# Attention inside a four-layer kernel: three tiles masked over 1920 columns, and one more quarter of the transposes on VectorE in every second pair of units

## The chip, the cores and the metric

The kernel runs on one core of a Trainium2 chip. The metric is device time in microseconds (us), from launch to end on that core; the median of three runs stands for a kernel. A single profiled execution gives the trace. In the trace, PE is TensorE's matmul side and PEld its weight load, DVE is VectorE, ACT is ScalarE, POOL is GpSimd, and SP is the engine that issues DMAs. A number such as L1306 is a line of the kernel.

## What is computed

The program chains four small networks over x of shape 2 x 2048 x 512. The change lies in the second, an attention block with 16 heads of 32 columns, a bias per score and a mask:

```python
q = (x @ Wq + bq).reshape(B, S, N_HEAD, HEAD_DIM).transpose(0, 2, 1, 3)
...
scores = jnp.einsum('bhqd,bhkd->bhqk', q / math.sqrt(HEAD_DIM), k)
scores = scores + attention_bias
scores = jnp.where(src_mask, -jnp.inf, scores.astype(jnp.float32))
probs = jax.nn.softmax(scores, axis=-1).astype(v.dtype)
ctx = jnp.einsum('bhqk,bhkd->bhqd', probs, v)
```

Here B is 2 and S is 2048. The bias alone is 2 x 16 x 2048 x 2048 f32. The embedding stage ahead of it makes q, k, v and a bf16 mask (0 or -1e38). The stage behind it is the feed-forward network with the last two layers.

## The kernel before

**Units and pairs.** A unit is 128 queries of one head against all 2048 keys. There are 2 x 16 x 16 = 512 units, worked off as 256 pairs. Pair p holds the even unit u = 2p and the odd unit u+1. Below, E0 to E3 are the four quarters (512 keys each) of the even unit of a pair and O0 to O3 those of its odd unit.

**One unit's way.** SP loads its bias tile (1 MB) into one of 8 buffers `at_tiles`. GpSimd adds the mask to the first 1792 columns (L1169; for the first three units L674, which runs at the end of the embedding stage). TensorE makes the scores in two halves of 1024 keys in the PSUM tensor `at_ps_s` (L1186), and adds the mask of the last 256 columns by a matmul with a bf16 identity (L1192). VectorE adds scores and bias tile half by half and keeps the row's extreme value in `at_rmin` (`scores`, L1306; each is a long instruction and a short read of the accumulator). ScalarE takes the exponential of the whole unit in place (`exp`, L1259). TensorE transposes the result, four blocks of 128 x 128 to a quarter (L1205), into one of three PSUM banks `at_ps_p`. A quarter is evicted to `at_prob_t` by ScalarE (`take`, L1267) or VectorE (`take`, L1315). TensorE multiplies a pair's eight quarters with v (`pv`, L1222, 64 records in the trace). VectorE copies the four partial sums out (`parts`, L1330), TensorE adds them (L1228), and VectorE scales the result (`context`, L1321 and L1324).

**Who evicts what.** Of each pair VectorE evicts E3 and O0; ScalarE evicts E0, E1, E2, then O2, O3 and, last, O1, six quarters.

**The order of the work.** It is written out by hand, engine by engine, and semaphores tie the engines together. In iteration p:

- TensorE runs the scores of unit u+2 (both halves), the adding of parts, the transposes E0 and E1, the first half of the scores of u+3, the transposes E2, E3 and O0, the second half of the scores of u+3, the transposes O1, O2 and O3, and then `pv` of the pair before.
- VectorE runs the second half of `scores` of u+2, `context`, `take` of E3 and O0, both halves of `scores` of u+3, `parts`, and the first half of `scores` of u+4.
- ScalarE runs `take` of the earlier pair's O1, `exp` of u+1, `take` of E0, E1 and E2, `exp` of u+2, and `take` of O2 and O3.

**The waits that matter here.** The scores of a half may be written only when VectorE has read the same half of the unit before (`s_sc`). `exp` of a unit waits for both its halves of `scores` (also `s_sc`). A transpose into a bank waits for the eviction of the quarter three before it in the order E0 to E3, O0 to O3, next E0 and so on (`s_pe`): E3 waits for E0's eviction, O0 for E1's. VectorE waits for nothing but the semaphores named in its next instruction, and everything written behind that instruction waits with it.

**Two numbers for the masked columns.** `at.pool_columns` (L982, in `attention_buffers`) is read at L673 and L674 alone, for the first `at.early` = 3 units. GpSimd's loop for the other 509 units (L1169) and TensorE's masking matmul (L1185 and L1189) read `PCOLS` (L1042), a number of its own.

```python
            for u in range(net.at.early):
                pool.wait_ge(net.at.s_bias[u], 16)
                pool.wait_ge(net.at.s_nm[u], 16)
                cols = net.at.tiles[u][:, 0:net.at.pool_columns]
                pool.tensor_tensor(cols, cols, net.at.negm[u][:, 0:net.at.pool_columns], ALU.add).then_inc(net.at.s_pool, 1)
```

Of the kernel before, what the change touches and what calls it, by code (L numbers as in the profile page):

```python
# [59 lines left out]
def after(eng, sem, n):  # L60

    if not isinstance(n, int) or n > 0:
        eng.wait_ge(sem, n)
# [904 lines left out]
def attention_buffers(nc, net, ctx, place):  # L968

    S = net.S  # L970
    RING = 8
    SPAN = RING * P

    def sb(name, shape, dt=F32):
        return place.enter_context(nc.sbuf_tensor(name, shape, dt))

    def sem(name):
        return ctx.enter_context(nc.semaphore(name))

    at = Parts()  # L980
    at.early = 3
    at.pool_columns = S - 256  # L982
    at.k_st, at.q_st, at.v_sb, at.tiles, at.negm = [None] * 2, [None] * 2, [None] * 2, [None] * RING, [None] * RING

    def kqv(i):
        at.k_st[i] = sb(f"at_k_stack{i}", [P, S], F32R)
        at.q_st[i] = sb(f"at_q_stack{i}", [P, SPAN], F32R)
        at.v_sb[i] = sb(f"at_v{i}", [P, S // P, HD])

    kqv(0)  # L990
    at.negm[0] = sb("at_negmask0", [P, S], BF16)
    at.p_t = [sb(f"at_prob_t{i}", [P, 2, S // P, P]) for i in range(2)]
    at.tiles[0] = sb("at_tiles0", [P, S])
    for s in range(1, RING):
        at.tiles[s] = sb(f"at_tiles{s}", [P, S])
        at.negm[s] = sb(f"at_negmask{s}", [P, S], BF16)
    kqv(1)
    at.cx_sb = sb("at_ctx_parts", [P, P])
    at.cx_all = sb("at_ctx_rows", [P, RING, D])
    at.rmin = sb("at_rmin", [P, RING, 2])  # L1000
    at.rsum = sb("at_rsum", [P, RING])
    at.rinv = sb("at_rinv", [P, 2])

    at.s_bias = [sem(f"at_bias_in{i}") for i in range(RING)]
    at.s_nm = [sem(f"at_negmask_in{i}") for i in range(RING)]
    at.s_kin = [sem(f"at_k_in{i}") for i in range(2)]
    at.s_qin = [sem(f"at_q_in{i}") for i in range(2)]
    at.s_vin = [sem(f"at_v_in{i}") for i in range(2)]
    at.s_pool = sem("at_bias_masked")

    B, QH = net.B, S // SPAN
    bias_v = net.given["bias"].rearrange("b h (t p) k -> b h t p k", p=P)
    mask_v = net.negm.rearrange("(t p) k -> t p k", p=P)
    kv = [a.rearrange("(h d) (b s) -> h b d s", d=HD, s=S) for a in (net.k_hi, net.k_lo)]
    qv = [a.rearrange("(h d) (b q s) -> h b q d s", d=HD, q=QH, s=SPAN) for a in (net.q_hi, net.q_lo)]
    vv = net.v.rearrange("(b t p) (h x) -> b h p t x", b=B, p=P, h=HEADS)

    def read_bias(sp, s, b, h, t):
        sp.dma_start(at.tiles[s][:], bias_v[b, h, t]).then_inc(at.s_bias[s], 16)

    def read_kq(sp, i, b, h, q):
        for part in range(4):
            rows_of = slice(part, P, 4)
            sp.dma_start(at.k_st[i][rows_of].bitcast(F32), kv[part // 2][h, b]).then_inc(at.s_kin[i], 16)
            sp.dma_start(at.q_st[i][rows_of].bitcast(F32), qv[part % 2][h, b, q]).then_inc(at.s_qin[i], 16)

    def read_v(sp, i, b, h):
        to = at.v_sb[i][:].rearrange("p (t j) d -> p t (j d)", j=TJ)
        sp.dma_start(to, vv[b, h]).then_inc(at.s_vin[i], 16)

    def read_mask(sp, s, w):
        sp.dma_start(at.negm[s][:], mask_v[w]).then_inc(at.s_nm[s], 16)

    at.read_bias, at.read_kq, at.read_v, at.read_mask = read_bias, read_kq, read_v, read_mask
    return at


def attention_stage(nc, net):
    B, S = net.B, net.S
# [8 lines left out]
    NP = NU // 2  # L1048
# [12 lines left out]
    with ExitStack() as ctx:  # L1061
# [27 lines left out]
        def bank(u, c):  # L1089

            x = u * CH + c
            return x % TB, x // TB
# [159 lines left out]
        @block.scalar  # L1252
        def _(act):
            cxv = net.ctx.rearrange("(b q t p) c -> (b q) p t c", p=P, t=RING, q=QH)

            def exp(u):
                s = u % RING
                act.wait_ge(s_sc, 2 * u + 2)
                act.activation(tiles[s][:, :], tiles[s][:, :], ACT.Exp, bias=rmin[:, s, 1:2], scale=-1.0,  # L1259
                               accum_out=rsum[:, s:s + 1]).then_inc(s_exp, 1)  # L1260

            def take(u, c):
                k, i = bank(u, c)
                pr, j = divmod(u, 2)
                after(act, s_pv, pr - 1)
                act.wait_ge(s_pt[k], i + 1)
                act.activation(p_t[pr % 2][:, j, 4 * c:4 * c + 4, :].rearrange("p t q -> p (t q)"), ps_p[k][:],  # L1267
                               ACT.Copy).then_inc(s_pe[k], 1)

            def store(pr):  # L1270
                if (pr // 4) % HEADS == HEADS - 1:
                    act.wait_ge(s_cxo, pr + 1)
                    of = slice(2 * (pr % 4), 2 * (pr % 4) + 2)
                    act.dma_start(cxv[pr // (4 * HEADS)][:, of, :], cx_all[:, of, :]).then_inc(s_st[pr % 4], 16)

            exp(0)
            for p in range(NP + 3):
                u = 2 * p
                if 1 <= p <= NP:
                    take(u - 1, 1)  # L1280
                if p < NP:
                    exp(u + 1)
                    for c in range(3):
                        take(u, c)
                    if u + 2 < NU:
                        exp(u + 2)
                    take(u + 1, 2)
                    take(u + 1, 3)
                if p >= 3:
                    store(p - 3)  # L1290
            for i in range(RING // 2):
                act.wait_ge(s_st[i], 16 * B * QH)

        @block.vector
        def _(dve):
            v = nc.vector

            def scores(u, a):
                s = u % RING
                if a == 0:  # L1300
                    dve.wait_ge(s_pool, u + 1)
                else:
                    dve.wait_ge(s_sc, 2 * u + 1)
                dve.wait_ge(s_qk, 2 * u + a + 1)
                half = tiles[s][:, a * HALF:(a + 1) * HALF]
                v.tensor_tensor_reduce(out=half, in0=ps_s[:, a * HALF:(a + 1) * HALF], in1=half, scale=-1.0,  # L1306
                                       scalar=-MAX_FLOOR if a == 0 else rmin[:, s, 0:1], op0=ALU.add, op1=ALU.min,
                                       accum_out=rmin[:, s, a:a + 1]).then_inc(s_sc, 1)

            def take(u, c):  # L1310
                k, i = bank(u, c)
                pr, j = divmod(u, 2)
                after(dve, s_pv, pr - 1)
                dve.wait_ge(s_pt[k], i + 1)
                v.tensor_copy(p_t[pr % 2][:, j, 4 * c:4 * c + 4, :].rearrange("p t q -> p (t q)"),  # L1315
                              ps_p[k][:]).then_inc(s_pe[k], 1)

            def context(pr):
                n, s, b, qh, h = place(2 * pr)
                dve.wait_ge(s_cxm, pr + 1)  # L1320
                v.reciprocal(rinv[:], rsum[:, s:s + 2]).then_inc(s_rv, 1)  # L1321
                after(dve, s_st[s // 2], 16 * (n // HEADS))
                dve.wait_ge(s_rv, pr + 1)
                v.tensor_tensor(cx_all[:, s:s + 2, h * HD:(h + 1) * HD],  # L1324
                                ps_c[:, P:P + 2 * HD].rearrange("p (j d) -> p j d", j=2),
                                rinv[:].unsqueeze(2).broadcast_to([P, 2, HD]), ALU.mult).then_inc(s_cxo, 1)

            def parts(pr):
                dve.wait_ge(s_pv, pr + 1)
                v.tensor_copy(cx_sb[:], ps_c[:, 0:P]).then_inc(s_cxs, 1)  # L1330

            for u in range(2):
                scores(u, 0)
                scores(u, 1)
            scores(2, 0)
            for p in range(NP + 2):
                u = 2 * p
                if u + 2 < NU:
                    scores(u + 2, 1)
                if p >= 2:  # L1340
                    context(p - 2)
                if p < NP:
                    take(u, 3)
                    take(u + 1, 0)
                if u + 3 < NU:
                    scores(u + 3, 0)
                    scores(u + 3, 1)
                if 1 <= p <= NP:
                    parts(p - 1)
                if u + 4 < NU:  # L1350
                    scores(u + 4, 0)
# [627 lines left out]
```

## Time and profile before

| | us |
|---|---|
| runs | 3650.6, 3651.71, 3653.76 |
| median | 3651.71 |
| the profiled execution | 3659.26 |
| its span, first to last instruction | 3657.1 |
| attention stage in it, about | 512 to 2554 |

Of the span TensorE is busy for 3576.4 us (98%), its weight loads for 2465.6 (67%), VectorE for 2269.9 (62%), ScalarE for 2184.4 (60%) and GpSimd for 2059.0 (56%). These are averages over three stages; in the attention stage all four engines and the DMAs are much busier than that. The span lies 2.2 us under the profiled execution's own time, and that lies 7.6 us (0.2%) above the median.

### The profile page before, as it was taken

What the parts mean: (1) busy time and instruction counts of PE and PEld (TensorE: products, weight loads), DVE (VectorE), ACT (ScalarE), POOL (GpSimd) and SP (SyncE); (2) the same over time, 40 slices, a digit from 0 to 9 for tenths busy, and PEclk for the clock granted to TensorE, in tenths of its full rate; (3) what the DMA queues carried; (4) which work ended last, traced back from release to release, by engine and by line L of the source; (5) the groups of instructions that cost most, each with busy time, mean ns of one, the idle gap of its engine ahead of it and who ended that gap; (6) DMA issues with size and microseconds to landing.
All of it is one profiled execution on the core that took longest, in us unless ns stands there. A gap on an engine that the chain in (4) does not pass through costs nothing. (4 is left out here: it accounts for less than half of the span.)

```text
span 3657.1 us, 79807 instructions
## 1 busy us (share of the span) xinstructions
PE 3576.4 (98%) x32028; PEld 2465.6 (67%) x32028; DVE 2269.9 (62%) x4509; ACT 2184.4 (60%) x3040; POOL 2059.0 (56%) x778
## 2 busy tenths in 40 slices
PE   5999989999999999999999999999999999999999
PEld 3444458888888888888888888888444444444444
DVE  5766758888888888888888888887211111111102
ACT  2433449999999999999999999998110210110110
POOL 1111149899998989899989899996310110110100
PEclk7999999999999999999999999999999999999998
DMA  4455489888898888988888988887300110110002
GB/s 158 184 194 198 172 340 355 319 320 325 339 374 333 323 328 325 370 344 324 323 324 335 387 329 323 325 322 258 128 23 12 35 35 12 47 46 28 30 23 92
DMA packets 211165, 828.34 MB, mean 226 GB/s; under 512 B 26208, under 2 KB 60144, under 8 KB 135536
## 3 DMA queue, kind: packets, MB, share of 16 engines
q1 hardware_dynamic: 204432, 814.83, 59.1%
q10 hardware_dynamic: 6368, 8.42, 0.6%
q8 instruction: 257, 4.21, 0.4%
q14 instruction: 108, 0.88, 0.1%
HBM read 731.93 MB, written 91.23 MB: 225 GB/s over the span
## 5 line engine op out<-in xcount | busy, mean ns | idle before, releaser
L1169 POOL TENSOR_TENSOR at_tiles<-at_tiles,at_negmask 128x1792 f32<-128x1792 f32 x509 | 1828.2, 3634 | 208.5 <-DMA at_tiles<-in_bias 177.3
L1259 ACT ACTIVATE at_tiles<-at_tiles,at_rmin 128x2048 f32<-128x2048 f32 x512 | 1025.2, 2002 | 54.8 <-DVE at_rmin L1306 54.1
L1205 PE MATMUL at_ps_p<-consts,at_tiles 128*128 128x128 f32 x8192 | 1026.1, 272 | 0.1
L1205 PEld LDWEIGHTS at_ps_p<-consts,at_tiles 128*128 128x128 f32 x8192 | 931.5, 142 | 36.6 <-ACT at_prob_t L1267 0.4
L1267 ACT ACTIVATE at_prob_t<-at_ps_p 128x512 f32<-128x512 f32 x1536 | 833.1, 597 | 128.5 <-PE at_ps_p L1205 126.9
L1306 DVE CUSTOM_DVE_ANT_0 at_tiles<-at_ps_s,at_tiles 128x1024 f32<-128x1024 f32 x512 | 624.4, 1219 | 116.9 <-PE at_ps_s L1186 113.0
L1186 PE MATMUL at_ps_s<-at_k_stack,at_q_stack 128*128 128x512 f32 x2048 | 676.2, 431 | 5.1 <-DVE at_rmin L1306 3.1
L1306 DVE CUSTOM_DVE_ANT_0 at_tiles<-at_ps_s,at_tiles,at_rmin 128x1024 f32<-128x1024 f32 x512 | 657.5, 1284 | 18.6 <-PE at_ps_s L1192 0.3
L1222 PE MATMUL at_ps_c<-at_prob_t,at_v 128*32 128x128 f32 x16384 | 500.3, 274 | 0.6 <-DVE at_ctx_rows L1324 0.6
L1222 PEld LDWEIGHTS at_ps_c<-at_prob_t,at_v 128*32 128x32 f32 x16384 | 431.6, 110 | 43.8 <-issue 43.0
L1553 PE MATMUL ff_ps_m<-ff_norm_t,ff_w 128*128 128x512 f32 x1024 | 445.4, 595 | 0.5 <-ACT ff_feats L1692 0.5
L1642 PE MATMUL ff_ps_m<-ff_w,ff_hid 128*128 128x512 f32 x1024 | 441.5, 593 | 0.0
L1186 PEld LDWEIGHTS at_ps_s<-at_k_stack,at_q_stack 128*128 128x128 f32 x2048 | 325.9, 189 | 89.1 <-issue 52.3
L1642 PEld LDWEIGHTS ff_ps_m<-ff_w,ff_hid 128*128 128x128 f32 x1024 | 194.1, 190 | 245.1 <-issue 245.1
L1746 POOL TENSOR_TENSOR ff_x<-ff_res,ff_b 128x512 f32<-128x512 f32 x32 | 40.6, 1272 | 565.3 <-DVE ff_x L1814 565.3
L1553 PEld LDWEIGHTS ff_ps_m<-ff_norm_t,ff_w 128*128 128x128 f32 x1024 | 194.8, 191 | 242.3 <-issue 238.9
L1678 ACT ACTIVATE ff_hid<-ff_ps_m,ff_b 128x512 f32<-128x512 f32 x128 | 88.0, 687 | 446.2 <-PE ff_ps_m L1553 446.1
L1315 DVE COPY at_prob_t<-at_ps_p 128x512 f32<-128x512 f32 x512 | 329.9, 686 | 21.2 <-PE at_ps_p L1205 6.9
L1808 DVE TENSOR_TENSOR ff_x<-ff_ps_m,ff_x 128x512 f32<-128x512 f32 x32 | 22.1, 692 | 458.1 <-PE ff_ps_m L1642 458.1
L1709 ACT ACTIVATE ff_norm_t<-ff_ps_t,ff_beta_columns,ff_g_columns 128x512 f32<-128x512 f32 x32 | 22.6, 778 | 409.2 <-PE ff_ps_t L1533 409.0
L1784 DVE TENSOR_TENSOR ff_res<-ff_ps_m,ff_res 128x512 f32<-128x512 f32 x32 | 22.1, 692 | 285.2 <-PE ff_ps_m L1621 285.2
L595 ACT ACTIVATE em_qk<-em_ps_q,em_bqk 128x512 f32<-128x512 f32 x64 | 44.0, 688 | 198.0 <-PE em_ps_q L414 172.0
(187 smaller groups left out, 2634.0 us busy)
## 6 DMA issues: line engine op xcount, KB each, us to landing
at_tiles<-in_bias SPq DMA_DIRECT2D x512, 1024.0 KB, 7.0
at_k_stack<-k_hi SPq DMA_DIRECT2D x128, 256.0 KB, 5.2
at_k_stack<-k_lo SPq DMA_DIRECT2D x128, 256.0 KB, 5.2
negm<-em_mask_out SPq DMA_DIRECT2D x32, 512.0 KB, 6.6
at_q_stack<-q_hi SPq DMA_DIRECT2D x128, 128.0 KB, 5.0
at_q_stack<-q_lo SPq DMA_DIRECT2D x128, 128.0 KB, 5.1
at_v<-v SPq DMA_DIRECT2D x64, 256.0 KB, 7.8
at_negmask<-negm SPq DMA_DIRECT2D x32, 512.0 KB, 9.9
```

Of the source, the lines that this page charges most:

```text
L595: act.activation(qk32[:, i % 2, :], ps_q[g % 3][:], ACT.Identity, bias=bqk[:, k, c:c + 1]).then_inc(s_qk32, 1)
L1169: pool.tensor_tensor(tiles[s][:, 0:PCOLS], tiles[s][:, 0:PCOLS], negm[s][:, 0:PCOLS], ALU.add).then_inc(s_pool, 1)
L1186: last = pe.matmul(out, q_st[n % 2][:, s * P:(s + 1) * P], k_st[n % 2][:, c * 512:(c + 1) * 512], start=True, stop=not masked)
L1205: last = pe.transpose(ps_p[k][:, y * P:(y + 1) * P], tiles[s][:, t * P:(t + 1) * P], ident)
L1222: last = pe.matmul(ps_c[g * HD:(g + 1) * HD, 0:P], v_sb[n % 2][:, t, :], p_t[pr % 2][:, j, t, :], start=(i == 0), stop=(i == QUART - 1))
L1259: act.activation(tiles[s][:, :], tiles[s][:, :], ACT.Exp, bias=rmin[:, s, 1:2], scale=-1.0, accum_out=rsum[:, s:s + 1]).then_inc(s_exp, 1)
L1267: act.activation(p_t[pr % 2][:, j, 4 * c:4 * c + 4, :].rearrange("p t q -> p (t q)"), ps_p[k][:], ACT.Copy).then_inc(s_pe[k], 1)
L1306: v.tensor_tensor_reduce(out=half, in0=ps_s[:, a * HALF:(a + 1) * HALF], in1=half, scale=-1.0, scalar=-MAX_FLOOR if a == 0 else rmin[:, s, ...
L1315: v.tensor_copy(p_t[pr % 2][:, j, 4 * c:4 * c + 4, :].rearrange("p t q -> p (t q)"), ps_p[k][:]).then_inc(s_pe[k], 1)
L1553: last = pe.matmul(ps_m[f % 4][:], w1[:, k, f * P:(f + 1) * P], hn_t[:, k, :], start=(k == 0), stop=(k == DC - 1))
L1642: last = pe.matmul(ps_m[j][:], hid[:, k, j * P:(j + 1) * P], w2[:, k, :], start=(k == 0), stop=(k == FC - 1))
L1678: act.activation(hid[:, f, :], ps_m[f % 4][:], ACT.Gelu_apprx_sigmoid, bias=b1[:, f:f + 1]).then_inc(s_gelu, 1)
```

## The change

Three edits:

```diff
@@ attention_buffers @@
     at = Parts()
     at.early = 3
-    at.pool_columns = S - 256
+    at.pool_columns = S - 128
@@ ScalarE's program in attention_stage @@
             for p in range(NP + 3):
                 u = 2 * p
-                if 1 <= p <= NP:
+                if 1 <= p <= NP and p % 2 == 1:
                     take(u - 1, 1)
@@ VectorE's program in attention_stage @@
                 if p < NP:
                     take(u, 3)
                     take(u + 1, 0)
+                    if p % 2 == 1:
+                        take(u + 1, 1)
                 if u + 3 < NU:
                     scores(u + 3, 0)
                     scores(u + 3, 1)
```

`PCOLS` is not touched. In the 128 odd pairs VectorE evicts O1; in the 128 even ones ScalarE still does.

On VectorE, in the pair with the units in `at_tiles2` and `at_tiles3` (an odd one), up to the scores of the unit in `at_tiles5`. Before:

```order
L1324 TENSOR_TENSOR at_ctx_rows<-at_ps_c,at_rinv 128x2x32
L1315 COPY at_prob_t1<-at_ps_p1 128x512
L1315 COPY at_prob_t1<-at_ps_p2 128x512
L1306 ISA at_tiles5,at_rmin<-at_ps_s,at_tiles5 128x1024
L1306 ISA at_rmin 128x1
```

Now:

```order
L1324 TENSOR_TENSOR at_ctx_rows<-at_ps_c,at_rinv 128x2x32
L1315 COPY at_prob_t1<-at_ps_p1 128x512
L1315 COPY at_prob_t1<-at_ps_p2 128x512
L1315 COPY at_prob_t1<-at_ps_p0 128x512
L1306 ISA at_tiles5,at_rmin<-at_ps_s,at_tiles5 128x1024
L1306 ISA at_rmin 128x1
```

A third copy, O1 from bank 0, stands between E3, O0 and the scores of the next pair's odd unit.

On ScalarE, in the same kind of pair, from the exponential of `at_tiles4` (the next pair's even unit) to the eviction behind that of `at_tiles5` (its odd unit). Before:

```order
L1259 ACTIVATE at_tiles4,at_rsum<-at_tiles4,at_rmin 128x2048
L1267 ACTIVATE at_prob_t1<-at_ps_p2 128x512
L1267 ACTIVATE at_prob_t1<-at_ps_p0 128x512
L1267 ACTIVATE at_prob_t1<-at_ps_p1 128x512
L1259 ACTIVATE at_tiles5,at_rsum<-at_tiles5,at_rmin 128x2048
L1267 ACTIVATE at_prob_t0<-at_ps_p1 128x512
```

Now:

```order
L1259 ACTIVATE at_tiles4,at_rsum<-at_tiles4,at_rmin 128x2048
L1267 ACTIVATE at_prob_t1<-at_ps_p2 128x512
L1267 ACTIVATE at_prob_t1<-at_ps_p0 128x512
L1259 ACTIVATE at_tiles5,at_rsum<-at_tiles5,at_rmin 128x2048
L1267 ACTIVATE at_prob_t0<-at_ps_p1 128x512
```

The eviction of O1 is gone; two evictions stand between the two exponentials.

On GpSimd, from the end of the embedding stage into attention. Before:

```order
L674 TENSOR_TENSOR at_tiles<-at_tiles,at_negmask 128x1792 x3
L135 UNCONDITIONAL_BRANCH
L1162 UNCONDITIONAL_BRANCH
L1169 TENSOR_TENSOR at_tiles<-at_tiles,at_negmask 128x1792 x509
L1061 UNCONDITIONAL_BRANCH
```

Now:

```order
L674 TENSOR_TENSOR at_tiles<-at_tiles,at_negmask 128x1920 x3
L135 UNCONDITIONAL_BRANCH
L1162 UNCONDITIONAL_BRANCH
L1169 TENSOR_TENSOR at_tiles<-at_tiles,at_negmask 128x1792 x509
L1061 UNCONDITIONAL_BRANCH
```

Three instructions are 128 columns wider; the other 509 are as before, and so is every instruction of TensorE. In the first three units the columns 1792 to 1919 get the mask twice, once from each engine.

## Rows read from the trace of the kernel before

**Rows 1.** Busy time by stretch of attention; columns: engines, clock, DMA share, GB/s.

```profile
core 0: us, PE busy (x) PEld busy (x) DVE busy (x) ACT busy (x) POOL busy (x), PEclk, DMA share, GB/s
1500.00:1900.00 400.00, 400.00 (x5477) 340.99 (x5476) 344.81 (x656) 364.65 (x506) 363.60 (x102) 1.00 0.89 340
```

**Rows 2.** TensorE's timeline over one pair: start us, length us, instructions.

```profile
1508.95 1.96 PE L1222 MATMUL at_ps_c<-at_prob_t,at_v 128*32 128x128 f32 x64
1510.84 1.19 PE L1186 MATMUL at_ps_s<-at_k_stack,at_q_stack 128*128 128x512 f32 x4
1511.87 0.28 PE L1192 MATMUL at_ps_s<-at_negmask,ident_bf 128*128 128x256 bf16 x1
1511.99 0.33 PE L1228 MATMUL at_ps_c<-consts,at_ctx_parts 128*128 128x64 f32 x2
...
1513.00 0.73 PE L1186 MATMUL at_ps_s<-at_k_stack,at_q_stack 128*128 128x512 f32 x2
1513.57 1.48 PE L1205 MATMUL at_ps_p<-consts,at_tiles 128*128 128x128 f32 x12
...
1516.86 0.41 PE L1222 MATMUL at_ps_c<-at_prob_t,at_v 128*32 128x128 f32 x5
```

**Rows 3.** TensorE's transposes O1, O2, O3 of the pair before that.

```profile
1507.54 1.48 PE L1205 MATMUL at_ps_p<-consts,at_tiles 128*128 128x128 f32 x12
```

**Rows 4.** VectorE's timeline over the same stretch; idle time ahead in brackets.

```profile
1506.78 1.29 DVE L1315 COPY at_prob_t<-at_ps_p 128x512 f32<-128x512 f32 x2
1507.98 1.22 DVE L1306 CUSTOM_DVE_ANT_0 at_tiles<-at_ps_s,at_tiles 128x1024 f32<-128x1024 f32 x1
...
1510.45 0.08 DVE L1306 DVE_READ_ACCUMULATOR2_ANT at_rmin<- 128x1 f32 x1
1510.98 0.29 DVE L1330 COPY at_ctx_parts<-at_ps_c 128x128 f32<-128x128 f32 x1 [0.44 <-PE at_ps_c L1222]
```

**Rows 5.** ScalarE's timeline over the same stretch.

```profile
1506.82 2.00 ACT L1259 ACTIVATE at_tiles<-at_tiles,at_rmin 128x2048 f32<-128x2048 f32 x1
1508.72 0.19 ACT L1259 ACTIVATION_READ_ACCUMULATOR at_tiles<-at_tiles,at_rmin 128x1 f32 x1
1508.81 1.56 ACT L1267 ACTIVATE at_prob_t<-at_ps_p 128x512 f32<-128x512 f32 x3
1510.57 2.01 ACT L1259 ACTIVATE at_tiles<-at_tiles,at_rmin 128x2048 f32<-128x2048 f32 x1 [0.20 <-DVE at_rmin L1306]
1512.48 0.19 ACT L1259 ACTIVATION_READ_ACCUMULATOR at_tiles<-at_tiles,at_rmin 128x1 f32 x1
1512.87 1.09 ACT L1267 ACTIVATE at_prob_t<-at_ps_p 128x512 f32<-128x512 f32 x2 [0.20 <-PE at_ps_p L1205]
1514.27 0.60 ACT L1267 ACTIVATE at_prob_t<-at_ps_p 128x512 f32<-128x512 f32 x1 [0.31 <-PE at_ps_p L1205]
```

**Rows 6.** Weight loads, each alone: third matmul of the scores, then first block of O0.

```profile
1511.17 0.19 PEld L1186 LDWEIGHTS at_ps_s<-at_k_stack,at_q_stack 128*128 128x128 f32 x1
...
1514.34 0.14 PEld L1205 LDWEIGHTS at_ps_p<-consts,at_tiles 128*128 128x128 f32 x1
```

**Rows 7.** A pair in which VectorE runs late: its timeline.

```profile
1363.73 0.22 DVE L1324 TENSOR_TENSOR at_ctx_rows<-at_ps_c,at_rinv 128x64 f32<-128x64 f32 x1
1364.36 1.29 DVE L1315 COPY at_prob_t<-at_ps_p 128x512 f32<-128x512 f32 x2 [0.40 <-PE at_ps_p L1205]
...
1368.31 0.29 DVE L1330 COPY at_ctx_parts<-at_ps_c 128x128 f32<-128x128 f32 x1 [0.20 <-PE at_ps_c L1222]
```

**Rows 8.** The weight load that waited there, and the same one a pair earlier.

```profile
1365.70 0.14 PEld L1205 LDWEIGHTS at_ps_p<-consts,at_tiles 128*128 128x128 f32 x1 [0.16 <-DVE at_prob_t L1315]
...
1357.59 0.14 PEld L1205 LDWEIGHTS at_ps_p<-consts,at_tiles 128*128 128x128 f32 x1
```

**Rows 9.** TensorE's `pv` of four pairs in a row around it.

```profile
1350.32 1.95 PE L1222 MATMUL at_ps_c<-at_prob_t,at_v 128*32 128x128 f32 x63
...
1358.23 1.96 PE L1222 MATMUL at_ps_c<-at_prob_t,at_v 128*32 128x128 f32 x64
...
1366.29 1.96 PE L1222 MATMUL at_ps_c<-at_prob_t,at_v 128*32 128x128 f32 x64
...
1374.21 1.06 PE L1222 MATMUL at_ps_c<-at_prob_t,at_v 128*32 128x128 f32 x29
```

**Rows 10.** Groups by form, 1500 to 1900 us: busy us, mean ns of one.

```profile
L1315 DVE COPY at_prob_t<-at_ps_p 128x512 f32<-128x512 f32 x101 | 65.1, 686 | 2.6 <-PE at_ps_p L1205 0.8
L1192 PE MATMUL at_ps_s<-at_negmask,ident_bf 128*128 128x256 bf16 x100 | 28.3, 283 | 0.0
```

**Rows 11.** GpSimd's last masks of the embedding stage, and VectorE's last work there.

```profile
487.42 3.77 POOL L674 TENSOR_TENSOR at_tiles<-at_tiles,at_negmask 128x1792 f32<-128x1792 f32 x1 [0.21 <-DMA at_negmask<-negm]
...
510.27 0.69 DVE L770 TENSOR_TENSOR em_v_out<-em_ps_q,em_bv 128x512 f32<-128x512 f32 x1 [2.74 <-PE em_ps_q L417]
```

**Rows 12.** Waits on GpSimd by VectorE, 700 to 2400 us: total, times, longest.

```profile
DVE at_tiles L1306 <- POOL at_tiles L1169: 2.2, 5, 0.5
```

## The prediction, as put on record before the changed kernel ran

> **What bounds the kernel now.** I read the busy times by stretch first, then the timelines of TensorE, VectorE and ScalarE over one pair, then single weight loads, and last a pair in which VectorE happens to run late. In a stretch of 400 us in the middle of attention TensorE is busy for all 400, at a granted clock of 1.00, while ScalarE has 364.7, GpSimd 363.6 and VectorE 344.8 [rows 1]. So TensorE is the bound there, and the other three have some 9 to 14% of room. A pair takes 1516.86 - 1508.95 = 7.91 us [rows 2]. Taking work from ScalarE and giving it to VectorE can't make TensorE's own work shorter. What the change does to the time is a question of whether some result now reaches TensorE too late.
>
> **Part 1, the masked columns.** The words of the change promise 1920 columns on GpSimd and 128 on TensorE. The code does that for GpSimd in three units of 512 and on TensorE in none. A mask of 1792 columns took 3.77 us in the last of the three early units; scaled by 1920/1792 it is 0.27 us longer, 0.8 us for the three. It is off the path: GpSimd ends them at 487.42 + 3.77 = 491.19, and attention can't start before VectorE's last copy at 510.27 + 0.69 [rows 11], so 19.8 us cover them. Without that cover the cost would be 0.8 us. I take 0.
>
> **Part 2, the moved eviction, in 128 of 256 pairs.** ScalarE loses a quarter. In VectorE's program the new copy of O1 stands between the copy of O0 and the scores of the next pair's odd unit. I follow it through the stretch of the timelines, as if that pair were an odd one.
>
> Step a, when the copy can start. VectorE is free for it at 1507.98, where it now begins the scores [rows 4]. The twelve transposes O1 to O3 begin at 1507.54; the last ends 1.48 us later, and one takes 0.27, so they follow each other by (1.48 - 0.27) / 11 = 0.11, and the fourth ends at 1507.54 + 0.33 + 0.27 = 1508.14 [rows 3]. From the end of a matmul to the waiting engine's start the rows show 0.07 us (`pv` ends at 1510.91, `parts` starts at 1510.98 [rows 2, 4]) to 0.10 (E2's fourth transpose ends at 1513.57 + 0.60 = 1514.17, ScalarE starts at 1514.27 [rows 2, 5]). The copy starts at about 1508.23, so VectorE **waits 0.25 us** that it doesn't wait today.
>
> Step b, the copy. Two copies and the start of what follows lie 1507.98 - 1506.78 = 1.20 apart, so one pushes the next by 0.60 [rows 4], though its mean is 0.69 [rows 10]. Delay of the scores of the next odd unit: 0.25 + 0.60 = **0.85 us**.
>
> Step c, who waits for that. Behind the copy stand both halves of `scores` and then `parts`. `parts` has 0.44 us of idle time ahead of it [rows 4], and is needed by TensorE only after the scores' mask; it moves to about 1511.33 and is still in time. But the second half of `scores`, done at 1510.53, is now done at 1511.38. TensorE's third matmul of the scores loads its weights at 1511.17 [rows 6] and needs that half free. By the late pair below, a load starts 0.05 after its release, here at 1511.43, 0.26 late. A late load hides less: where a scores load waits, two matmuls take 0.57 to the next one (1513.00 to 1513.57), so the mask's matmul goes at 1512.00 in place of 1511.87 [rows 2]: 0.13 lost. That isn't the last word, since ScalarE comes later still.
>
> Step d, ScalarE. Its `exp` of the same unit starts at 1510.57, right behind VectorE's 1510.53, having waited 0.20 [rows 4, 5]. It now starts at 1511.42. ScalarE's own gain, one quarter less before this `exp`, is lost in that wait. From the start of an `exp` to the next eviction, back to back, are 1508.81 - 1506.82 = 1.99 us [rows 5]; so E0 and E1 are evicted from 1513.41 on, 1.09 us for both, until 1514.50, where it was 1513.96. The first block of O0 goes into E1's bank. Its weights load at 1514.34 now [rows 6] and at 1514.50 + 0.05 = 1514.55 then, **0.21 late**. E2's and the next `exp` are back on time, as 0.31 us of idle time stand ahead of E2 [rows 5].
>
> Step e, what a late load costs. The trace has such a place. VectorE's two copies started at 1364.36, 0.40 behind what preceded them [rows 7], and ended at 1365.65; TensorE's load of a transpose waited for that until 1365.70. Measured from the start of `pv`, 1358.23, it is 7.47, against 1357.59 - 1350.32 = 7.27 a pair earlier [rows 8, 9], thus 0.20 late. The pair took 1366.29 - 1358.23 = 8.06 us against 7.91: 0.15 lost [rows 9]. So TensorE hides 0.05 of a late load, and the cost here is 0.21 - 0.05 = **0.16 us**. The 0.13 of step c isn't added: E1's eviction is tied to VectorE and ScalarE, not to TensorE, so what TensorE has lost before only shortens its wait there. The pair after that, at 7.92 (1374.21 - 1366.29), also shows how far VectorE's lateness is free: 0.24 us of it, by the shorter idle time ahead of `parts`, 0.20 for 0.44 [rows 4, 7], cost 0.01.
>
> The sum: the free part is 0.85 - 0.16 = 0.69 us, and 128 x 0.16 = 20.5 us. Against the profiled execution, 3659.3 + 20.5 = 3679.8; that execution lies 7.6 us above the median of the runs, so the median comes to 3651.7 + 20.5 = **3672 us**, 0.6% slower. The bounds of the new wait: if O1's transposes were ready when VectorE comes, the delay would be 0.60, below the free 0.69, and the cost 0; if no cover held, 128 x 0.85 = 109 us. I stay near the small end, since each cover has its row. An error of 0.05 us in the 0.85 moves the sum by 6.4 us, so my own range for this case is 3662 to 3684.
>
> The Trainium skill, "VectorE: DVE Perf Modes", section "The DRAIN you can't avoid", says that the next VectorE instruction does not start until the pipeline of the last one is empty. The trace does not agree for these copies, which follow each other by less than their own length. By that rule of the Trainium skill the sum would be that of rival 4 below, by the rows it is the one above.
>
> **The rivals.**
>
> Rival 1, no difference. The delay stays under the 0.69 us that are free: O1's wait shrinks to less than 0.1 us, or TensorE has more play than one late pair shows. For it: ScalarE and VectorE both have idle time in each pair [rows 4, 5]. Against it: the order of TensorE's transposes fixes when O1 is there. Time 3652; an error of 0.1 us in steps a and b leaves 128 x 0.06 = 8 us.
>
> Rival 2, faster: the change does what its words say after all, and TensorE masks 128 columns. One masking matmul issues 0.12 us ahead of the next (1511.87 to 1511.99 [rows 2]; its mean of 0.28 [rows 10] overlaps what follows); half of that 512 times would be 31 us, 3621. It could only win if `PCOLS` followed `at.pool_columns`, which the code denies. What remains for faster is that ScalarE's relief helps a wait that I don't see; the row of TensorE, busy 400 of 400, speaks against it.
>
> Rival 3, slower by much more. The delay of 0.85 is not made up within the pair: ScalarE's late evictions push its next `exp`, and each later transpose waits too. It decides if ScalarE's 0.31 + 0.20 us of idle time [rows 5] go elsewhere; one more tenth or two per pair of TensorE gives 128 x 0.3 = 38 us, 3690, and all of it 3761.
>
> Rival 4, the copy takes a full turn: each pushes the next by its whole 0.69 us. The delay is then 0.94, the cost 0.25, 128 x 0.25 = 32 us, 3684. The 1.20 us for two copies [rows 4] speak against it.
>
> GpSimd is no rival: VectorE waited for it 5 times in 1700 us, 2.2 us in all [rows 12], and a slower loop only gives it more time.
>
> **How the numbers follow.** The forecast, 3662 to 3684, has 0.64; rival 1 has 0.18, rival 3 has 0.09, rival 4 has 0.05, faster has 0.04. A measurement of this kernel can tell about 0.2%, or 7.3 us, from no change. Faster by more is 0.04. Within it is rival 1, 0.18. Slower is the rest, 0.64 + 0.09 + 0.05 = 0.78. The range takes in rival 1 at 3651 and rival 4 with some room, to 3690; the upper part of rival 3 and faster stay out.
>
> **What would show it.** In the changed trace: 509 masks of 1792 columns on GpSimd, and masking matmuls of 256 columns as before. VectorE idle for 0.2 to 0.3 us ahead of the third copy of every second pair. ScalarE idle for about 1.5 us ahead of every fourth `exp`, waiting for `at_rmin`. TensorE's weight loads waiting at L1186 for `at_rmin` and at L1205 for ScalarE's `at_prob_t`, 128 times each. Pairs of 7.9 and 8.1 us in turn. If two pairs still take 15.85 us, the free part was larger than 0.69; if ScalarE is late for E2 as well, rival 3 has it. I am wrong altogether if GpSimd's or the DMAs' time decides a pair.

## The result, and the profile after

| | before | changed |
|---|---|---|
| median of the first runs, us | 3651.51 (3650.6 to 3653.76) | 3690.2 (3689.86 to 3690.79) |
| ratio, 95% interval | | 1.0105 (1.0088 to 1.0123) |
| the profiled execution | 3659.26 | 3690.01 |
| its span | 3657.1 | 3687.9 |

The kernel became slower, as forecast, but by 38.7 us in the medians where 20.5 was worked out. The median also lies outside the 3662 to 3684 that the prediction gives as its own range. The two traces differ by 30.8 us, and the two edits of the eviction alone, against the kernel before on another chip, by 31.1 (`evict_only`, below), so 31 is the loss to explain.

The line of `pv` (L1222) has the shortest, the median and the longest of its matmuls in ns, and then the start of the first and of the last, which gives the length of the attention stage. First the kernel before, then the changed one:

```profile
L1222 PE MATMUL at_ps_c<-at_prob_t,at_v x16384: 272/273/297, 533.6 to 2551.7; 128*32 128x128 f32 x200
```

```profile
L1222 PE MATMUL at_ps_c<-at_prob_t,at_v x16384: 272/273/297, 532.8 to 2582.3; 128*32 128x128 f32 x200
```

That is 2018.1 us before and 2049.5 now, 31.4 longer: all of the loss lies in attention. From that last start to the end of the span it is 3657.1 - 2551.7 = 1105.4 us before and 3687.9 - 2582.3 = 1105.6 now. The same view for the experiments is the measure used below, called the attention length. Each kernel has it from one trace; it differed by less than 0.1 us between the changed kernel and its twin without the mask edit, while whole executions of one kernel spread by up to 15 us.

By form, the masks of the changed kernel:

```profile
L1169 POOL TENSOR_TENSOR at_tiles<-at_tiles,at_negmask 128x1792 f32<-128x1792 f32 x509 | 1827.6, 3633 | 238.8 <-DMA at_tiles<-in_bias 210.2 <-DMA at_negmask<-negm 28.0
...
L1192 PE MATMUL at_ps_s<-at_negmask,ident_bf 128*128 128x256 bf16 x512 | 145.0, 283 | 0.0
...
L674 POOL TENSOR_TENSOR at_tiles<-at_tiles,at_negmask 128x1920 f32<-128x1920 f32 x3 | 11.7, 3931 | 29.7 <-DMA at_negmask<-negm 29.7
```

So three masks are wider, and TensorE still masks 256 columns 512 times: part 1 does what the code says and not what the words say.

By stretch, 1500 to 1900 us [rows 1]:

```profile
1500.00:1900.00 400.00, 400.00 (x5366) 332.43 (x5359) 354.60 (x673) 340.97 (x473) 356.80 (x100) 1.00 0.88 337
```

TensorE still counts as busy for 400 of 400 us, with 5366 matmul records where there were 5477: fewer by 2%. Its busy time says nothing here, since short waits lie inside the modelled lengths of matmuls. VectorE has 9.8 us more, ScalarE 23.7 less, and both have room.

VectorE at the end of an odd pair of the changed kernel [rows 4 answer to it]:

```profile
1336.08 1.29 DVE L1315 COPY at_prob_t<-at_ps_p 128x512 f32<-128x512 f32 x2
1337.53 0.69 DVE L1315 COPY at_prob_t<-at_ps_p 128x512 f32<-128x512 f32 x1 [0.17 <-PE at_ps_p L1205]
1338.14 1.22 DVE L1306 CUSTOM_DVE_ANT_0 at_tiles<-at_ps_s,at_tiles 128x1024 f32<-128x1024 f32 x1
...
1340.61 0.08 DVE L1306 DVE_READ_ACCUMULATOR2_ANT at_rmin<- 128x1 f32 x1
```

The scores follow 1338.14 - 1336.08 = 2.06 us behind the first copy, where it was 1.20: a delay of 0.86. Of it 0.61 is the copy, and 0.25 the wait for O1 (the bracket shows only the 0.17 in which the engine was wholly idle).

ScalarE in the same stretch [rows 5 answer to it]:

```profile
1338.11 1.08 ACT L1267 ACTIVATE at_prob_t<-at_ps_p 128x512 f32<-128x512 f32 x2
1340.73 2.01 ACT L1259 ACTIVATE at_tiles<-at_tiles,at_rmin 128x2048 f32<-128x2048 f32 x1 [1.53 <-DVE at_rmin L1306]
1342.64 0.19 ACT L1259 ACTIVATION_READ_ACCUMULATOR at_tiles<-at_tiles,at_rmin 128x1 f32 x1
1342.73 1.56 ACT L1267 ACTIVATE at_prob_t<-at_ps_p 128x512 f32<-128x512 f32 x3
```

From the two evictions to the exponential it is 1340.73 - 1338.11 = 2.62 us, where from the three it was 1510.57 - 1508.81 = 1.76: 0.86 more, VectorE's delay. The time of the eviction that ScalarE no longer does has gone into the wait for VectorE, now 1.53 us for 0.20. E0, E1 and E2 now follow each other without idle time behind the late exponential. ScalarE's E1 alone, by a narrow stretch of its timeline:

```profile
1343.21 0.59 ACT L1267 ACTIVATE at_prob_t<-at_ps_p 128x512 f32<-128x512 f32 x1
```

And TensorE's weight loads [rows 6 answer to them], the third of the scores and, alone, the first block of O0:

```profile
1340.74 0.30 PEld L1186 LDWEIGHTS at_ps_s<-at_k_stack,at_q_stack 128*128 128x128 f32 x2 [0.33 <-DVE at_rmin L1306]
...
1343.91 0.14 PEld L1205 LDWEIGHTS at_ps_p<-consts,at_tiles 128*128 128x128 f32 x1
```

The scores' load starts 0.05 behind VectorE's 1340.69, as expected, and 0.29 later in the pair than before (2.51 behind `pv` for 2.22). O0's load starts 1343.91 - 1338.23 = 5.68 behind the start of `pv`, where before it was 1514.34 - 1508.95 = 5.39 [rows 2, 6]. It starts 0.11 behind E1's end, 1343.80, and not 0.05. The pairs, by the start of `pv` in TensorE's timeline:

```profile
1338.23 1.95 PE L1222 MATMUL at_ps_c<-at_prob_t,at_v 128*32 128x128 f32 x64
...
1346.41 1.96 PE L1222 MATMUL at_ps_c<-at_prob_t,at_v 128*32 128x128 f32 x64
...
1354.34 0.32 PE L1222 MATMUL at_ps_c<-at_prob_t,at_v 128*32 128x128 f32 x4
```

8.18 and 7.93 us in turn: every second pair loses 0.25 us, and 128 x 0.25 = 32 is the loss.

### The profile page after: what moved, and what is told of

Its sections match the earlier page's. It is cut to its first block and busy times, and to the rows that moved or that the text cites. A ratio compares the mean times of both kernels' runs of the same rounds, so it can differ in the third digit from the quotient of the medians.

```text
span 3687.9 us, 79807 instructions
## 1 busy us (share of the span) xinstructions
PE 3606.9 (98%) x32028; PEld 2448.2 (66%) x32028; DVE 2346.9 (64%) x4637; ACT 2091.9 (57%) x2912; POOL 2059.1 (56%) x778
## 5 line engine op out<-in xcount | busy, mean ns | idle before, releaser
L1205 PE MATMUL at_ps_p<-consts,at_tiles 128*128 128x128 f32 x8192 | 1042.3, 273 | 0.0
L1205 PEld LDWEIGHTS at_ps_p<-consts,at_tiles 128*128 128x128 f32 x8192 | 927.6, 142 | 56.6 <-issue 0.4
L1267 ACT ACTIVATE at_prob_t<-at_ps_p 128x512 f32<-128x512 f32 x1408 | 754.1, 597 | 82.1 <-PE at_ps_p L1205 81.7
L1186 PE MATMUL at_ps_s<-at_k_stack,at_q_stack 128*128 128x512 f32 x2048 | 695.4, 437 | 6.1 <-DVE at_rmin L1306 4.1
L1222 PE MATMUL at_ps_c<-at_prob_t,at_v 128*32 128x128 f32 x16384 | 500.3, 274 | 0.6 <-DVE at_ctx_rows L1324 0.6
L1222 PEld LDWEIGHTS at_ps_c<-at_prob_t,at_v 128*32 128x32 f32 x16384 | 431.6, 110 | 43.8 <-issue 43.1
L1315 DVE COPY at_prob_t<-at_ps_p 128x512 f32<-128x512 f32 x640 | 418.3, 687 | 57.1 <-PE at_ps_p L1205 50.1
L1186 PEld LDWEIGHTS at_ps_s<-at_k_stack,at_q_stack 128*128 128x128 f32 x2048 | 316.2, 189 | 117.6 <-issue 52.6
L654 POOL TENSOR_TENSOR em_gs_norms<-em_gs_norms,em_half 128x2 f32<-128x2 f32 x32 | 28.5, 890 | 237.0 <-DVE em_gs_norms L689 237.0
```

The lines of the kernel that those rows point to most:

```text
L1186: last = pe.matmul(out, q_st[n % 2][:, s * P:(s + 1) * P], k_st[n % 2][:, c * 512:(c + 1) * 512], start=True, stop=not masked)
L1205: last = pe.transpose(ps_p[k][:, y * P:(y + 1) * P], tiles[s][:, t * P:(t + 1) * P], ident)
L1222: last = pe.matmul(ps_c[g * HD:(g + 1) * HD, 0:P], v_sb[n % 2][:, t, :], p_t[pr % 2][:, j, t, :], start=(i == 0), stop=(i == QUART - 1))
```

## The experiments

The experiments ran in three batches on other chips, each with the kernel before beside it, whose medians were 3657.8, 3658.2 and 3657.8 us. Some expectations name absolute times from the first chip's 3651.5; each result is compared with the kernel before of its own batch.

**Is it the eviction alone?** `evict_only` leaves `at.pool_columns` at S - 256 and keeps the other two edits.

> The two edits of the eviction alone; at.pool_columns stays S - 256. My theory: the three wider masks lie under 19 us of cover, so this kernel takes the changed kernel's time, 3690 us, within 1 us. Rival: the mask edit has a part in the loss; then this comes out nearer to the kernel before, by whatever that part is.

Measured: 3688.9 us, ratio 1.0087 (1.0071 to 1.0103). The attention length is that of the changed kernel:

```profile
L1222 PE MATMUL at_ps_c<-at_prob_t,at_v x16384: 272/273/298, 532.2 to 2581.7; 128*32 128x128 f32 x200
```

2049.5 us, as in the changed kernel; the median is 1.3 us under the changed kernel's, where within 1 was expected. The three wider masks cost nothing in attention.

**Is it the copy, or its place?** `copy_late` moves VectorE's copy of O1:

```diff
                 if u + 3 < NU:
                     scores(u + 3, 0)
                     scores(u + 3, 1)
+                if p < NP and p % 2 == 1:
+                    take(u + 1, 1)
                 if 1 <= p <= NP:
                     parts(p - 1)
```

> VectorE still evicts O1 in every second pair, ScalarE does not, but the copy stands behind both halves of the scores of the next odd unit. My theory: the loss comes from the scores being 0.86 us late for ScalarE's exponential, so here it is gone: 3652 us, within 4. Rival: the extra copy on VectorE costs wherever it stands (a busier VectorE, traffic on PSUM or on the tile); then 3680 to 3690.

Measured: 3659.7 us against 3657.8, ratio 1.0007 (0.9998 to 1.0017). VectorE's timeline at the place:

```profile
1327.60 1.28 DVE L1306 CUSTOM_DVE_ANT_0 at_tiles<-at_ps_s,at_tiles,at_rmin 128x1024 f32<-128x1024 f32 x1
1328.81 0.08 DVE L1306 DVE_READ_ACCUMULATOR2_ANT at_rmin<- 128x1 f32 x1
1328.81 0.69 DVE L1315 COPY at_prob_t<-at_ps_p 128x512 f32<-128x512 f32 x1
1329.41 0.28 DVE L1330 COPY at_ctx_parts<-at_ps_c 128x128 f32<-128x128 f32 x1
```

The copy is the same, it now waits for nothing, and `parts` absorbs it in its idle time. The attention length is 532.9 to 2553.5, 2020.6 us: 2.5 over the kernel before, where the change has 31.4. The expected 3652 us was missed by the level of the chip, and the expected absence of a loss held: 1.9 us in the medians. The move of the eviction is all but free; its place costs.

**Twice the dose.** `every_pair` drops both tests of `p % 2`, so that VectorE evicts O1 in all pairs.

> VectorE evicts O1 in all 256 pairs, in the place of the change. My theory: each pair loses its 0.25 us, twice the loss of the change: 3651 + 2 x 32 to 2 x 38, thus 3715 to 3727 us. Rival: with one sixth of its evictions gone in every pair ScalarE catches up, and the loss grows by less than half as much again: 3690 to 3705.

Measured: 3721.1 us, ratio 1.0172 (1.0152 to 1.0192); attention 532.7 to 2614.1, 2081.4 us, 63.3 more than before. That is twice 31.4 within 1%. Of the waits from 700 to 2400 us:

```profile
ACT at_tiles L1259 <- DVE at_rmin L1304: 346.7, 209, 2.0
...
PEld at_ps_s L1186 <- DVE at_rmin L1304: 70.5, 208, 0.7
```

ScalarE waits once in each pair of 8.1 us, 209 times in this stretch, and makes up nothing.

**How much delay is free?** Three kernels leave all evictions as before and add, in odd pairs, a sum over a constant tile in the place of the change's copy. It waits for nothing, and its result is used by nothing.

```diff
                     take(u, 3)
                     take(u + 1, 0)
+                    if p % 2 == 1:
+                        v.tensor_reduce(net.at.junk[:], net.rot_c[:].rearrange("p b d -> p (b d)")[:, 0:512], AX.X, ALU.add)
```

> ScalarE and VectorE evict as in the kernel before. In every second pair VectorE does an added sum over 512 columns of a constant tile (about 0.6 us) where the change has its copy; the result is used by nothing. It delays the scores by about 0.60 with no wait for TensorE. My theory: the free part is 0.6, so the cost is 0 to 0.03 us in 128 pairs, 3651 to 3656 us. Rival: cost is in proportion to VectorE's added time, 0.25 x 0.60 / 0.86 = 0.17 us, 3674 us.

> All evictions as in the kernel before; VectorE's added sum in every second pair has 752 columns, which by the 0.61 us that 512 columns cost delays the scores by 0.61 x (752 + 50) / (512 + 50), about 0.87 us, as much as the change does, with no wait for TensorE. My theory: the loss is the delay past the free 0.6, whatever it is made of: 0.25 us in 128 pairs, 31 to 33 us over the kernel before. Rival: the move of the eviction itself matters (ScalarE does one more eviction here, O1's bank comes free later); then the loss is more than 4 us away from the change's 31.

> The same with 1000 columns, a delay of about 1.13 us. My theory: past the free part each 0.1 us of delay costs 0.1 us a pair, so 1.13 - 0.61 = 0.52 us in 128 pairs, 66 us over the kernel before. Rival: part of a longer delay is made up by idle time elsewhere, under 50 us.

| kernel | columns | median, us | ratio (interval) | attention length | over before |
|---|---|---|---|---|---|
| `idle_060` | 512 | 3658.0 | 0.9999 (0.9990 to 1.0009) | 2018.6 | 0.5 |
| `idle_085` | 752 | 3683.1 | 1.0065 (1.0050 to 1.0080) | 2046.2 | 28.1 |
| `idle_110` | 1000 | 3714.5 | 1.0149 (1.0134 to 1.0164) | 2079.2 | 61.1 |

VectorE's timeline of `idle_085` gives the delay itself:

```profile
1333.53 1.29 DVE L1316 COPY at_prob_t<-at_ps_p 128x512 f32<-128x512 f32 x2
1334.74 0.93 DVE L1347 TENSOR_REDUCE at_junk<-rot_c 128x1 f32<-128x752 f32 x1
1335.58 1.22 DVE L1307 CUSTOM_DVE_ANT_0 at_tiles<-at_ps_s,at_tiles 128x1024 f32<-128x1024 f32 x1
```

The sum pushes the scores by 0.84 us. 28.1 / 128 = 0.22 us a pair, so 0.62 are free. In `idle_110` the sum pushes the scores by 1.10 (1346.74 to 1347.84), 0.26 more, which cost (61.1 - 28.1) / 128 = 0.26. Past 0.62 the loss grows as the delay does, and the change's delay of 0.86 gives 0.24, which is its loss within 0.01. With the evictions as before the loss is nearly the same, so neither the moved eviction nor traffic of the copy has a part of more than a few us in it. The forecasts for the two longer sums, 31 to 33 and 66 us, were 3 and 5 too high; of these the delays, 0.84 for 0.87 and 1.10 for 1.13, account for about 4 us each.

**The missing 0.06.** `one_wait` is the changed kernel with a wait of TensorE moved:

```diff
                 for c in chunks:
-                    if c == 0:
+                    if c == 0 and u % 2 == 0:
                         pe.wait_ge(s_exp, u + 1)
...
                     for y in range(4):
                         t = 4 * c + y
+                        if c == 3 and y == 1 and u % 2 == 0:
+                            pe.wait_ge(s_exp, u + 2)
```

> The changed kernel, but the wait for the odd unit's exponential stands on the second transpose of E3 in place of the first of O0, so that O0 waits for E1's eviction alone. My theory: in the changed kernel O0's load starts 0.11 us after E1's eviction where a load with one wait starts 0.05 after it, since the second wait is an instruction of its own on TensorE's queue; taking it off gives back 0.06 us x 128, 7 to 8 us of the 31. Rival: the second wait costs nothing and the 0.06 has another cause: no change against the changed kernel.

Measured: 3682.8 us, ratio to before 1.0064 (1.0049 to 1.0079); attention 533.3 to 2574.8, 2041.5 us, 8.0 under the changed kernel. E1's eviction and then O0's load, each by a narrow stretch of its engine's timeline:

```profile
1340.65 0.58 ACT L1269 ACTIVATE at_prob_t<-at_ps_p 128x512 f32<-128x512 f32 x1
```

```profile
1341.29 0.14 PEld L1207 LDWEIGHTS at_ps_p<-consts,at_tiles 128*128 128x128 f32 x1
```

0.06 by the printed digits, where the changed kernel has 0.11, and 8.0 / 128 = 0.06 us a pair came back. It came back in the odd pairs, which take 8.10 us for 8.18; the even ones have 7.92 for 7.93. So this load, and not that of the scores, sets the odd pair, and the wait for `s_exp` at O0's first transpose, long fulfilled, cost the time. The Trainium skill, "Perfetto Trace Analysis", section "Identifying Dependency Chains", says that an instruction that waits on several engines may have extra semaphore instructions put in front of it. Here both semaphores come from ScalarE; the 0.06 us fit such an instruction, which the trace doesn't show.

**What the words say.** `words_done` is the changed kernel with `PCOLS = S - 128` too.

> The changed kernel with PCOLS = S - 128 as well, so that it does what its words say: GpSimd masks 1920 columns in all units, TensorE 128. My theory: TensorE saves 0.05 us at each of the four masks of two pairs, but the one ahead of the late exponential falls into its wait, so 3 x 0.05 x 128 = 20 us come back of the 31: 11 us slower than the kernel before. Rival: GpSimd, at 3.63 x 1920 / 1792 + 0.06 = 3.95 us a unit, becomes the bound together with its waits for the bias and gives less or nothing back: 20 to 35 us slower.

Measured: 3677.6 us, ratio 1.0047 (1.0031 to 1.0064); attention 533.4 to 2570.5, 2037.1 us, 19.0 over before. So 12.4 us came back, not 20, by the size one mask of the two in each pair. I put the lost ones on waits for VectorE, and the last four runs tested that. In the kernel before, VectorE ends the first half of the scores of u+2 just ahead of the load of the same half of u+3; VectorE's line, then TensorE's:

```profile
1512.86 0.08 DVE L1306 DVE_READ_ACCUMULATOR2_ANT at_rmin<- 128x1 f32 x1
```

```profile
1513.00 0.30 PEld L1186 LDWEIGHTS at_ps_s<-at_k_stack,at_q_stack 128*128 128x128 f32 x2
```

The load starts 0.06 behind 1512.94. `order_e2`, `order_192` and `order_128` put four more transposes ahead of it:

```diff
-                    transposes(u, (0, 1))
+                    transposes(u, (0, 1, 2))
                     if u + 3 < NU:
                         qk(u + 3, 0)
-                    transposes(u, (2, 3))
+                    transposes(u, (3,))
```

> The kernel before with one edit on TensorE: the transposes E2 stand ahead of the first half of the scores of the next odd unit, not behind it. My theory: in the kernel before that half's first weight load waits for VectorE's scores of the unit before in every pair (it starts 0.05 us after VectorE ends, 0.06 behind the slot that the transposes leave it); with four more transposes ahead of it the wait is covered: 0.05 to 0.06 us x 256, 12 to 15 us less than before. Rival: no such wait, or E3 and O0 now meet VectorE's evictions later: no change, within 4 us.

> The kernel before with both numbers at S - 128 and the evictions as before. My theory: of the two masks that TensorE shortens by 0.05 us in each pair, only the second shortens the pair; the first only lengthens the wait for VectorE at the scores half behind it. GpSimd needs 3.95 us a unit and the pair 7.87, so GpSimd is at its bound: 5 to 13 us less than before. Rival: both masks count and GpSimd keeps up: 27 us less. Another rival: GpSimd with its waits for the bias is the bound: no gain or a loss.

> The order of the first run here and both numbers at S - 192. My theory: the wait for VectorE is covered, so both masks count, 0.027 us each: 13 us from the order and 14 from the masks, 25 to 29 us less than before. Rival: GpSimd's 3.82 us a unit together with its waits for the bias is the bound, and no more than the order's 13 is gained.

> The same order with both numbers at S - 128. My theory: TensorE alone would need 7.76 us a pair, GpSimd 2 x 3.95 = 7.90, so GpSimd sets the pair and VectorE waits for it at L1306: 5 to 10 us less than before, worse than S - 192. Rival: GpSimd has room that I don't see (its records are rough), and the gain is 13 + 27 = 40 us.

| kernel | median, us (before: 3657.8) | ratio (interval) | attention length | against before |
|---|---|---|---|---|
| `order_e2` | 3637.6 | 0.9956 (0.9944 to 0.9969) | 2004.8 | -13.3 |
| `mask_128` | 3644.6 | 0.9963 (0.9951 to 0.9976) | 2004.3 | -13.8 |
| `order_192` | 3638.3 | 0.9947 (0.9933 to 0.9960) | 1998.2 | -19.9 |
| `order_128` | 3634.4 | 0.9938 (0.9926 to 0.9950) | 1993.4 | -24.7 |

The order gives its 13 us of attention, as expected, which fits a wait for VectorE of 0.05 us in each pair. The median of `order_e2` is 20 under, since three of its five executions were some 8 us shorter than the other two; the point on the median, below, comes back to that. But the masks give no more with the order than without it: 11.4 on top of `order_e2`, 13.8 alone, where both masks of a pair would have given 27. Masks of 192 columns give 6.6 on top of the order, where 14 was expected of two and 7 is one. `mask_128` came just past its 5 to 13 us, `order_192` missed its 25 to 29, and my reason for the lost mask was wrong. TensorE's weight loads around the two masks, first in the kernel before and then in `order_128`, show another:

```profile
1511.87 0.10 PEld L1192 LDWEIGHTS at_ps_s<-at_negmask,ident_bf 128*128 128x128 bf16 x1 [0.28 <-issue]
1511.88 0.31 PEld L1228 LDWEIGHTS at_ps_c<-consts,at_ctx_parts 128*128 128x128 f32 x2
1512.05 0.26 PEld L1205 LDWEIGHTS at_ps_p<-consts,at_tiles 128*128 128x128 f32 x2
```

```profile
1319.01 0.10 PEld L1192 LDWEIGHTS at_ps_s<-at_negmask,ident_bf 128*128 128x128 bf16 x1 [0.27 <-issue]
1319.02 0.31 PEld L1228 LDWEIGHTS at_ps_c<-consts,at_ctx_parts 128*128 128x128 f32 x2
1319.19 0.20 PEld L1205 LDWEIGHTS at_ps_p<-consts,at_tiles 128*128 128x128 f32 x1
```

From the mask's load to the load of the next transpose it is 0.18 us with 256 columns and with 128. The two weight loads of L1228 follow the mask at once and take as long whatever the mask's length. Only the second mask of a pair, with a transpose behind it, shortens the pair when it is halved. Its matmul and the transpose's, first in the kernel before and then in `order_128`:

```profile
1515.34 0.28 PE L1192 MATMUL at_ps_s<-at_negmask,ident_bf 128*128 128x256 bf16 x1
1515.46 1.48 PE L1205 MATMUL at_ps_p<-consts,at_tiles 128*128 128x128 f32 x12
```

```profile
1322.44 0.23 PE L1192 MATMUL at_ps_s<-at_negmask,ident_bf 128*128 128x128 bf16 x1
1322.51 1.48 PE L1205 MATMUL at_ps_p<-consts,at_tiles 128*128 128x128 f32 x12
```

Here it is 0.12 us with 256 columns and 0.07 with 128, the 0.05 that counts. That the loads of L1228 are what sets the time behind the first mask is read from the rows and wasn't tried by itself.

GpSimd held. A mask of 1920 columns takes 3.89 us in the mean, but such masks overlap: in `order_128`, eight of them take 30.70 us, 3.84 each, or 7.68 to a pair of 7.83 (`pv` to `pv`), and GpSimd still idles:

```profile
1381.80 30.70 POOL L1169 TENSOR_TENSOR at_tiles<-at_tiles,at_negmask 128x1920 f32<-128x1920 f32 x8 [0.73 <-DMA at_tiles<-in_bias]
```

From 700 to 2400 us `mask_128` has these waits:

```profile
POOL at_tiles L1169 <- DMA at_tiles<-in_bias: 41.7, 32, 3.4
...
DVE at_tiles L1306 <- POOL at_tiles L1169: 7.6, 17, 0.5
```

Its waits for the bias shrank from 155.1 us to 41.7, and VectorE waited 17 times, 7.6 us in all, where it was 2.2 [rows 12]. GpSimd was not the bound that my expectations made of it: `order_128` was to gain 5 to 10 us and less than `order_192`, and it gained 24.7 and more. It is faster than both kernels of this case.

## Why the prediction was right or wrong, point by point

**What bounds.** Right. TensorE's own work is the same, and the loss is a result that comes late.

**Part 1.** Right: three masks, 3.93 us each in the mean for 3.66, and no time lost (`evict_only`).

**Steps a and b, the delay.** Right: 0.25 of wait and 0.61 of copy, 0.86 for 0.85. Where the wait wasn't there and only 0.61 was left, the loss was gone (`idle_060`).

**Step c.** Right in kind and nearly in size: the third load of the scores waits for VectorE, 109 times in 1700 us. It was 0.29 us late for 0.26, and the mask behind it 0.17 (3.09 behind `pv` for 2.92) for 0.13. `parts` had no trouble.

**Step d, the chain over ScalarE.** Right in kind and off in size. The exponential waits 1.5 us, E1 comes late, and O0 waits for it. I had the load 0.21 us late; it was 5.68 - 5.39 = 0.29. Nearly all of the difference is the last link. I took 0.05 from an eviction to the load it releases, from a transpose of O3 that has one semaphore to wait for [rows 7, 8]. O0's first transpose has two, and the link takes 0.11 (`one_wait`: 8.0 us in all came back without the second). That was to be seen in the code of `transposes`, where `c == 0` adds the wait for `s_exp`. E2 and the next exponential were not quite back on time either: they start 5.45 and 5.93 us behind `pv` where it was 5.32 and 5.81. With the pair 0.25 longer that costs nothing more.

**Step e, what is free.** This is where the term of the sum failed. 0.16 us a pair was worked out and 0.25 measured, with 0.69 us free where 0.62 are. Besides the 0.06 above, I let TensorE hide 0.05 of a late load, from one place; here it hid 0.04 (0.29 late, 0.25 lost). The other few hundredths are digits of rows. The prediction says that 0.05 us of error in the delay moves the sum by 6.4 us. An error in the free part does the same; it was 0.08 to 0.09, or 11 us, on a sum of 20.5. A sum that is a small difference of two large times needs each link from an instruction of the same kind.

**From the sum to the median.** The forecast put the loss onto the first chip's median of 3651.7. Of the 38.7 us between the medians 31.4 are in attention and 7 are not, and behind attention the two traces are alike. The 31.4 alone would have lain inside the prediction's own range, 10 to 32 us above 3651.7; the 7 put the median outside it. Later runs of the kernel before lay between 3646.9 and 3661.8, with medians near 3658. Two traces show where such a spread lies; first the last 134.9 us of `order_e2`, then the last 140 us of `order_128`, the same work:

```profile
3500.00:3634.90 134.90, 125.23 (x402) 57.10 (x401) 25.48 (x40) 16.67 (x35) 0.00 (x0) 0.94 0.17 63
```

```profile
3492.00:3632.00 140.00, 130.94 (x405) 60.61 (x403) 25.47 (x40) 16.80 (x36) 0.00 (x0) 0.90 0.17 63
```

The granted clock was 0.94 in the one and 0.90 in the other, and the stretch 5 us longer. The trace of `idle_060` is of the shorter kind too: 1100.2 us from the last start of `pv` to its end, where the kernel before has 1105.4, and an execution of 3652.8 us with the attention of the kernel before. Whether the first four runs of the kernel before were all of the shorter kind can't be seen, since they left no traces.

**The rivals.** Rival 1 (no difference) fell in this place and nearly holds with the copy behind the scores, or without the wait for O1. Rival 2: what its words promise would have given back 12 us, not 31, and the kernel would still be slower. Rival 3: the median came out at its 3690, by chance, as 7 us of it lie outside attention; its mechanism did not appear: the next pair takes 7.93 us again, and twice the dose gave twice the loss. Rival 4: no, the copies follow each other by 0.60 to 0.61; that its 32 us are about the measured loss is chance. The Trainium skill, "VectorE: DVE Perf Modes", section "The DRAIN you can't avoid", which the prediction sets beside this rival, says also that a next instruction which is not held starts earlier. The copies, 0.60 apart at a mean length of 0.69, are in line with that.

**The signs in the trace.** ScalarE's 1.5 us and the 1792 columns came as written, and so did pairs of two lengths in turn, with 8.18 for 8.1. VectorE's idle time ahead of the third copy is 0.17 where 0.2 to 0.3 was said. The waits of L1205 for ScalarE's `at_prob_t` do not appear in the list of waits: each is a tenth of a microsecond or less and has to be looked for load by load.

## What to carry to other kernels

An engine with 14% of idle time is not free to take work at any point of its program. Look at what stands behind the new instruction and how soon that is needed, and put the instruction where the engine idles anyway; here the same copy costs 31 us ahead of the scores and 2.5 behind them. A constant that exists twice is to be followed to each of its readers before its effect is priced. And when TensorE is the bound and shows as busy 100% in the profile, as here, its short waits are to be sought in the starts of its weight loads.

## What the runs showed of the hardware that was not expected

- A second semaphore on an instruction of TensorE cost 0.06 us though it had long been fulfilled: O0's load started 0.11 us behind the end of the eviction that it waits for, and 0.06 without that semaphore (`one_wait`).
- Halving a masking matmul of 256 columns (bf16) saved 0.05 us with a transpose behind it (0.12 to 0.07) and nothing with the two f32 weight loads of L1228 behind it (0.18 both times).
- TensorE's busy time stayed at 400 of 400 us while attention took 1.6% longer (2049.5 us for 2018.1).
- Masks of 1920 columns on GpSimd followed each other by 3.84 us at a mean length of 3.89, so the mean overstates what a queue of them takes.
